# A gated delta-rule recurrence in blocks: older blocks' far products over four PSUM banks, and ScalarE's half-level spreading moved to where blocks meet

**Trace summary.** The page is one execution under the profiler, slowest core; times in us unless marked ns, Lnnn a source line. Parts: engine busy times, 40 slices in busy tenths (PEclk is TensorE's granted clock), DMA queues, the critical chain, the costliest instruction groups (busy, mean ns, idle before and its releaser), DMA issues. The chain is left out here.

```text
span 755.1 us, 10810 instructions; the slowest of 8 cores (748.6 to 755.1 us)
## 1 busy us (share of the span) xinstructions
PE 625.4 (83%) x3708; PEld 447.1 (59%) x3708; DVE 404.1 (54%) x1272; ACT 278.9 (37%) x790; POOL 213.5 (28%) x343
## 2 busy tenths in 40 slices
PE   2999998678878786988675898699789897199997
PEld 1777776437447545954464465488655554177775
DVE  3676665677885996178612565511264665232222
ACT  1566664435334425141413564521053463021110
POOL 0133336744874586072101190000100100000000
PEclk9999998796797877558776597989876899589999
DMA  4334341765221221011206920195000000000000
GB/s 116 111 110 149 122 148 56 128 104 140 85 77 35 85 85 56 24 62 56 111 1 111 184 74 1 27 362 198 1 1 1 1 2 2 25 0 1 1 0 15
DMA packets 29072, 54.06 MB, mean 72 GB/s; under 512 B 17973, under 2 KB 19895, under 8 KB 27960
## 3 DMA queue, kind: packets, MB, share of 16 engines
q1 hardware_dynamic: 29018, 53.37, 24.9%
HBM read 50.47 MB, written 1.44 MB: 69 GB/s over the span
## 5 line engine op out<-in xcount | busy, mean ns | idle before, releaser
L534 DVE SCALAR_TENSOR_TENSOR a_acc<-bank,a_scalars,a_acc 128x254 f32<-128x254 f32 (+2 forms) x144 | 59.1, 471 | 30.8 <-ACT a_acc L955 30.5
L1114 PE MATMUL bank<-a_xnT,a_wbuf 128*128 128x256 f32 x320 | 74.0, 387 | 0.0
L1114 PEld LDWEIGHTS bank<-a_xnT,a_wbuf 128*128 128x128 f32 x320 | 61.6, 194 | 9.6 <-issue 1.5
L1150 PEld LDWEIGHTS bank<-a_head,a_beta 128*128 128x128 f32 x256 | 44.0, 250 | 4.5 <-DVE a_head L706 3.0
L2121 DVE TENSOR_TENSOR e_hidden<-e_gated,bank 128x256 f32<-128x256 f32 x28 | 11.8, 420 | 63.6 <-PE bank L2182 63.6
L1150 PE MATMUL bank<-a_head,a_beta 128*128 128x128 f32 (+3 forms) x256 | 42.2, 322 | 1.5 <-DVE a_head L706 1.5
L2137 ACT ACTIVATE e_gated<-bank 128x256 f32<-128x256 f32 x28 | 10.8, 384 | 73.9 <-PE bank L2174 71.7
L769 POOL TENSOR_TENSOR a_head<-a_head,a_beta 128x256 f32<-128x256 f32 x16 | 12.9, 807 | 78.3 <-ACT a_head L973 78.3
L1189 PE MATMUL bank<-a_spread_near,a_xn 64*128 64x128 f32 (+1 forms) x128 | 25.3, 487 | 10.4 <-ACT a_xn L1014 10.4
L2188 PE MATMUL bank<-g_moe_down,e_hidden 128*128 128x256 f32 x112 | 31.4, 404 | 0.5 <-DVE e_hidden L2121 0.5
L2174 PE MATMUL bank<-e_xnT,w_moe_gate 128*128 128x256 f32 x112 | 30.7, 398 | 0.0
(11 more groups left out here) (319 smaller groups left out, 1508.3 us busy)
## 6 DMA issues: line engine op xcount, KB each, us to landing
a_rows<-near_groups SPq DMA_DIRECT2D x30, 512.0 KB, 3.8
a_wbuf<-in_a_w SPq DMA_DIRECT2D x16, 640.0 KB, 5.1
w_moe_gate<-in_e_wg SPq DMA_DIRECT2D x1, 3584.0 KB, 12.4
w_moe_up<-in_e_wu SPq DMA_DIRECT2D x1, 3584.0 KB, 24.0
g_moe_down<-in_e_wd SPq DMA_DIRECT2D x1, 3584.0 KB, 33.5
a_far_dots<-in_m_codes SPq DMA_DIRECT2D x8, 384.0 KB, 5.7
w_moe_gate<-in_m_scales SPq DMA_DIRECT2D x24, 128.0 KB, 8.7
a_dots<-in_a_wo SPq DMA_DIRECT2D x1, 2048.0 KB, 7.6
```

The source lines that it names most:

```text
L534: conv_step.rise(dve.scalar_tensor_tensor(acc[p][:, c, :, late:], bank[:, :, 0:T - late], scalar(h, 4 * c + j), acc[p][:, c, :, late:], AL ...
L1114: ins = pe.matmul(o, w[:, c, i * P:(i + 1) * P], xnT[:, c, :], start=(c == 0), stop=(c == KT - 1))
L1150: return pe.matmul(o, centring, rhs, start=first, stop=last)
```

**Old kernel.**

| what | value |
| --- | --- |
| time, median of 3 executions | 760.38 us (758.59 to 760.73) |
| the profiled execution: its own time | 756.95 us |
| its span, slowest core (core 3) | 755.1 us |
| spans of the 8 cores | 748.6 to 755.1 us |
| mean granted TensorE clock, core 3 | 0.833 |
| TensorE busy | 625.4 us, 83% |
| VectorE busy | 404.1 us, 54% |
| ScalarE busy | 278.9 us, 37% |
| GpSimd busy | 213.5 us, 28% |
| far products (L1206) | 384 entries, 24.6 us |
| granted clock at 240.9 to 244.3 us, and at 245.5 to 247.6 | 1.00, 1.00 |
| granted clock at 303.1 to 314.9 us, and at 316.7 to 320.4 | 0.57, 0.50 |
| far products, first and last start | 182.5 and 319.9 us |

**Task.**

```python
def step(S, xs):
    q_t, k_t, v_t, a_t, b_t = xs
    Sk = jnp.einsum('bhvk,bhk->bhv', S, k_t)
    S = a_t[..., None] * S - (b_t[..., None] * (Sk - v_t))[..., None] * k_t[:, :, None, :]
    o_t = jnp.einsum('bhvk,bhk->bhv', S, q_t)
    return (S, o_t)
...
o = (o - mu) * lax.rsqrt(var + 1e-05) * ln_g + ln_b
o = (o * g).reshape(B_, T_, H * DV)
return o @ Wo.T
```

**Patch.** Three edits. In TensorE's stream the older blocks' far products are made in one call over all four banks, after the waits for `q_lifted` and `reduced`, instead of in two calls of two banks, one ahead of these waits. In ScalarE's stream the first eight heads' spreading for the next block moves from group 4 to group 7, between the copy of the turned block and `copy_far`; the last eight heads' moves from group 5 to group 0 of the next block, after the squares. The work itself, its operands and its number of instructions stay.

```diff
--- before.py
+++ after.py
@@ -1078,6 +1078,10 @@
                     if n and x % PER_CHUNK == 0:
                         copy_out(n // PER_CHUNK - 1)
                         squares(n // PER_CHUNK - 1)
+                    if x == 0 and n:
+                        spread_far(k, range(8, 16))
+                    if n == 1:
+                        spread_far(0, range(8, 16))
                     if n > PER_CHUNK and x % PER_CHUNK == 1:
                         inverse_root(n // PER_CHUNK - 1)
                     if n > PER_CHUNK and x % PER_CHUNK == 3:
@@ -1087,12 +1091,11 @@
                     if x == PER_BLOCK - 1 and k < BLOCKS - 1:
                         copy_pack(packed_u[0][:, 0:4])
                         packs[0] += 1
-                    if n == 0 or (x == 4 and k < BLOCKS - 1):
-                        if n:
-                            weighed.wait(act, turn_index(n - 1))
-                        spread_far(0 if n == 0 else k + 1, range(0, 8))
-                    if n == 1 or (x == 5 and k < BLOCKS - 1):
-                        spread_far(0 if n == 1 else k + 1, range(8, 16))
+                    if n == 0:
+                        spread_far(0, range(0, 8))
+                    if x == PER_BLOCK - 1 and k < BLOCKS - 1:
+                        weighed.wait(act, turn_index(n - 1))
+                        spread_far(k + 1, range(0, 8))
                     if x == PER_BLOCK - 1 and k < BLOCKS - 1:
                         copy_far(k + 1)
                 copy_out(CHUNKS - 1)
@@ -1196,10 +1199,10 @@
                         ins = pe.transpose(target[:, i * P:(i + 1) * P], view[:, 4 * r + i], g_ident)
                     return ins
 
-                def far(k, sources, first=0, last=LANES // PACK, banks=range(PACK)):
+                def far(k, sources, first=0, last=LANES // PACK):
 
                     for w in range(first, last):
-                        for r in banks:
+                        for r in range(PACK):
                             part = slice(ROWS * r, ROWS * (r + 1))
                             for src in sources:
                                 tile = packed_u[0] if src == k - 1 else packed_u[1 + src]
@@ -1215,11 +1218,10 @@
                         if k:
                             far_laid[k + 1].wait(pe, 2 * (k + 1) * PACK)
                             turn_free()
-                            far(k + 1, range(k), banks=(2, 3))
                         q_lifted.wait(pe, lifts_before(n + 1))
                         reduced.wait(pe, reduced_before(n))
                         if k:
-                            far(k + 1, range(k), banks=(0, 1))
+                            far(k + 1, range(k))
                         u_aged.wait(pe, n + 1)
                         block_done.wait(pe, k + 1)
                         turn_free()
```

**Forecast.** Layer 0's recurrence chain was taken as the bound, TensorE alone at a block's end; 4.4 + 1.4 + 3.5 + 2.5 = 11.8 us less gave 748.8 us, range 744.5 to 754.

**After the run.** The edit saved 2.7% of the run time.

The changed kernel takes 739.56 us (735.7 to 741.77, 4 executions) against 759.99 us before on the same chip (758.59 to 760.73): a ratio of 0.9728, 95% interval 0.9683 to 0.9773, 20.4 us less.

A forecast was written before the change was run, and what follows sets the result against it.

The forecast's parts named there:

- What bounds the kernel there: Layer 0's recurrence: a chain VectorE, TensorE, ScalarE and back, with TensorE alone setting the pace at a block's end.
- a falling clock as the way to a slower kernel: TensorE's idle time goes, its clock halves; some eight stretches at 1.7 us more end near 763 us; slower: chance 0.03.
- The third meeting: Older blocks' 128 entries over four banks at 58 ns each: 11.80 us become 7.4, 4.4 us less.
- group 6's lead: Third meeting's share, some 1.2 us, of the 2.5 us forecast for group 6's waits in both blocks.
- The hold behind the spreading: Group 5, second and third block: ScalarE's spreading delays TensorE's copy; moved, it comes some 1.8 us sooner, 3.5 us together.
- Group 6's own wait: TensorE's idle 1.61 us in the second block's group 6, partly covered by VectorE; 2.5 us less for both blocks.
- the second meeting's banks: Older blocks' 64 entries over four banks at 31 ns each: 3.40 us become 2.0, 1.4 us less.
- The new places of the spreading: First half in ScalarE's 2.46 us gap, second behind the next group's squares: next to nothing, perhaps 0.1 us delay.
- The early start of two banks: Older blocks' products begun ahead of the waits: claimed to buy nothing, since every wait behind them had already ended.

**Why the prediction was right about the two waits and wrong in its size.**

The kernel was forecast at 748.8 us (744.5 to 754) and took 739.56. **The main cause of the measured 20.4 us:** two waits of the chain became shorter, one for the older blocks' products and one for ScalarE's copy, and in these stretches TensorE's clock was full on many cores where it had been half. At the third meeting of blocks, where the older blocks' products run in four banks in place of two, 29.05 us became 20.22; in group 6 of the second and third block, where ScalarE's spreading no longer held TensorE's copy, 9.39 and 11.05 us became 6.34 and 6.97. That is 16.0 of the recurrence's 19.3 us; the second meeting gave 2.1 us. These are stretches between VectorE's last steps of two groups; a meeting has two of them, and its last stretch runs from the last step of group 7 to that of the next block's group 0.

- *What bounds the kernel there, and that all of it lies on the path.* Right. With the four banks alone the recurrence took 12.9 us less, with the spreading alone 10.0 us less, with both 19.3: each is on the path, and they share some 3.6 us.
- *The step that failed: durations were taken over at the clock that the rows of before had, and the clock was counted only as a danger.* The forecast priced the third meeting's 128 entries at 58 ns each, half clock, and named a falling clock as the way to a slower kernel. The trace went the other way. The 58 ns were right for half clock (7.23 us for 128 on two cores) but two of eight cores ran them at full clock in 3.92 us and four at a mixture. With the four banks alone, seven of eight did.
- *The third meeting, forecast 4.4 us for the banks and some 1.2 us of group 6's lead, measured 8.8.* The 11.80 us of before were themselves a mixture: they began at full clock. At half clock throughout, two banks took 13.21 us and four 7.23, so at equal clock the banks are worth 6.0 us; the last stretch says the same, 20.97 against 14.95 us. Of the other 2.8 us, 2.3 are clock (22.5 us on the two cores at half clock throughout, 20.22 in the median), and 0.5 came with the spreading alone, which took the meeting to 28.57 us: the older products began some 1.8 us sooner against VectorE's last step of group 7, and gave 1.4 us of it back since they now ran at half clock from the first (13.21 in place of 11.80).
- *The hold behind the spreading, forecast 3.5 us in the two blocks, measured 7.1.* As a wait it had the forecast size: with only the first eight heads' spreading put back and TensorE multiplying zeros in the wait, the clock stayed full and the hold alone cost 1.81 us in the second block and 1.47 in the third. The rest is clock: TensorE had stood idle for 2.2 us, the granted clock fell from 1.00 to 0.50 at once behind it, and group 6's products ran at half, 1.31 us in the second block; in the third group 5 too ran at 0.60 before the change, 2.1 us more. The forecast read the idle time before an instruction as its whole price.
- *Group 6's own wait, forecast 2.5 us in both blocks, and the second meeting's banks, 1.4 us.* The stretch of group 7, in which that wait ends, became 1.25 us shorter in the second block and 0.5 in the third. The second meeting was to give 2.65 us, half of the wait included, and gave 2.1. The banks alone gave about what was forecast: with the spreading in its old place and full clock, 16.98 to 17.38 against 18.40 us, 1.0 to 1.4. The last stretch of this meeting, at full clock, took 9.7 us before, 8.3 to 8.6 with the banks alone, 6.4 with the spreading alone and 6.6 to 6.9 with both: the spreading was worth more here than forecast, and on top of it the banks gave nothing. And with the whole change the clock fell at this meeting on five of eight cores, where before it had been full on seven: the last stretch took 8.9 to 9.8 us there. The danger that the forecast named was real here, and it took back some 2.5 us on those cores.
- *The new places of the spreading cost nothing.* Right. The copy of the four banks began 0.03 to 0.04 us behind VectorE's read that it waits for anyway, on all cores and at all three meetings, and the stretch into which the other half of the spreading went, behind group 0 of the next block, kept its time (6.14 us before and after in the third block).
- *The early start of two banks bought nothing.* Right for the third meeting and wrong for the second. There it was so only in the kernel before, where the older products' two calls followed each other without a gap. With the spreading moved, the second meeting took 16.23 us with the early start and 19.31 with both calls of two banks behind the waits; at full clock the last stretch took 6.4 and 8.0. So the four banks in place of the early start gained nothing there, 16.32 against 16.23 us. At the third meeting the older products began some 0.3 us ahead of VectorE's last step of group 7 either way, and at half clock the last stretch took 20.9 to 21.2 us in both. Against the changed kernel, two banks at a time behind the waits cost 9.3 us.

Of the clock's two parts one was shown by changing that alone: multiplying zeros in the hold keeps the clock full in the group behind it and gives 4.5 us of the recurrence back. It is not all that lowers the clock there: with the whole change and no such wait, two of eight cores still ran the second block's group 6 at 0.67. The other part, what the number of row groups has to do with the clock, is counted and not explained. At the third meeting, of the cores that began the older products at full clock, all 11 with two row groups at a time lost it, 1.1 to 2.2 us in; with four, 12 of 27 lost it, 1.1 to 2.7 us in, and 15 kept it. Cores that began at half clock stayed there, 13 with two and 13 with four. The clearest pair is the kernel before and the one with the four banks alone, 7 of 7 lost and 7 of 7 kept; in the pair made on one chip with only the order of the products changed it is 4 of 4 lost against 4 of 6, which alone would show little. And at the second meeting two row groups kept full clock for 3.40 us on seven cores of the kernel before. Why this is so, and what decides between the cores of one execution, is not shown. The page "TensorE: Matmul & The Clock Gate" of the Trainium skill says in its part on the clock gate that the default state is throttled and activity releases the throttle; that the clock falls behind an idle TensorE agrees with it (2.2 us idle, then 0.50). By the same rule a TensorE that the profile shows as busy without a gap should come back to full clock; here it stayed at 0.50 through 13.21 us of products in two row groups and through 7.23 us in four, and the measurement decides.

**What to carry to other kernels.**

An idle wait of TensorE in a chain costs its length and then the clock of what follows: price it at both levels, and test it by giving TensorE harmless work in the wait, which shows the two shares apart. Before a duration is scaled, look at the granted clock in windows over that very stretch, as one average can hide a start at full speed; and small products that use a quarter of the rows belong in as many row groups side by side as there are. When two edits touch neighbouring stretches, expect them to share their gain, since a clock kept in one place may be lost in the next, and an early start that buys nothing in the kernel before may buy something once the other edit is in.

**What was not expected of the hardware.**

- With 32-row products in two row groups, 128 entries took 13.21 us at half clock (103 ns each) and 64 took 3.40 us at full clock (53 ns); in four, 7.23 us (56 ns) and 3.91 us (31 ns). Four groups were 1.7 to 1.8 times as fast as two at either clock. "TensorE: Matmul & The Clock Gate" of the Trainium skill, in its part on packing small matmuls, has small products run at the same time when each has row groups of its own, which agrees with these rows.
- TensorE can be busy by the profile for 13.21 us in two row groups, and for 7.23 us in four, at half clock without coming back to full. Products that began at full clock at the third meeting kept it in four row groups on 15 of 27 cores, and in two on none of 11.
- The clock differs between the 8 cores of one execution that run the same program: the third meeting's last stretch took from 9.28 to 14.95 us in the profiled execution of the changed kernel, where before it took 21.25 to 21.29 on seven cores.
